# AdaLN block with linear attention and routed experts: gate folded into the shared down weights on POOL, split window reads, and more products of constants

**Trace summary.** The page is one execution under the profiler, slowest core; times in us unless marked ns, Lnnn a source line. Parts: engine busy times, 40 slices in busy tenths (PEclk is TensorE's granted clock), DMA queues, the critical chain, the costliest instruction groups (busy, mean ns, idle before and its releaser), DMA issues.

```text
span 113.0 us, 2643 instructions
## 1 busy us (share of the span) xinstructions
PE 98.6 (87%) x683; PEld 89.0 (79%) x683; DVE 78.5 (69%) x359; ACT 61.2 (54%) x174; POOL 63.4 (56%) x103
## 2 busy tenths in 40 slices
PE   5979998999999999999899659798799999999500
PEld 4469876998988999899879549687789999999400
DVE  0399769889889879699998973565456476667700
ACT  1424358777673877377336923665557866752100
POOL 7825993993227473852663471036607746766760
PEclk9995579999999999999999985999999999999996
DMA  2995769999941230330123594068889801101100
GB/s 62 199 300 165 210 235 283 365 310 420 406 200 70 76 137 5 140 128 12 70 76 140 146 312 173 0 171 266 265 219 280 260 9 34 46 24 33 46 1 0
DMA packets 11878, 17.78 MB, mean 157 GB/s; under 512 B 1529, under 2 KB 9996, under 8 KB 11608
## 3 DMA queue, kind: packets, MB, share of 16 engines
q1 hardware_dynamic: 9736, 13.20, 36.6%
q0 software_dynamic: 1760, 4.21, 10.3%
q10 hardware_dynamic: 368, 0.20, 1.3%
HBM read 10.77 MB, written 6.25 MB: 151 GB/s over the span
## 4 chain that ended last, share of the span: by engine, by line
PE 68%; DMA 12%; DVE 4%; issue 4%; SPq 3%; ACT 2%; POOLq 1%; POOL 1%
PE bank L1521 17%; PE bank L1543 7%; DMA win<-table 7%; PE bank L1494 5%; PE bank L1481 5%; PE bank L1473 5%; PE bank L1380 4%; PE bank L1385 4%; DMA mods<-modin 3%; PE bank L1398 3%; PE bank L1345 3%; PE bank L1437 3%; PE bank L1509 2%; DMA table<-pay,pos 2%; PE bank L1411 2%
## 5 line engine op out<-in xcount | busy, mean ns | idle before, releaser
L1521 PE MATMUL bank<-xt,w_now 128*128 128x128 f32 x184 | 25.9, 288 | 0.0
L1521 PEld LDWEIGHTS bank<-xt,w_now 128*128 128x128 f32 x184 | 23.7, 202 | 0.3 <-issue 0.2
L389 POOL DMA_INDIRECT table<-pay,pos x16 | 16.1, 1008 | 13.1 <-DVE pos L931 8.9
L406 POOL DMA_INDIRECT out<-yg,number x18 | 17.7, 983 | 10.2 <-issue 5.2
L1045 DVE TENSOR_TENSOR acte<-bank,sge 128x256 f32<-128x256 f32 x23 | 9.7, 423 | 13.3 <-ACT sge L605 8.4
L1543 PE MATMUL bank<-wdn,acte 128*128 x92 | 14.6, 282 | 1.9 <-DVE outside L1038 0.8
L605 ACT ACTIVATE sge<-bank 128x256 f32<-128x256 f32 x23 | 8.9, 385 | 12.9 <-PE bank L1521 12.9
L590 ACT COPY w_now<-wgu 128x512 f32 x23 | 14.2, 624 | 1.3 <-issue 1.0
L1543 PEld LDWEIGHTS bank<-wdn,acte 128*128 128x128 f32 x92 | 12.1, 191 | 2.9 <-issue 2.7
L406 POOL DMA_INDIRECT out<-yg,win x5 | 4.9, 987 | 8.5 <-DVE yg L1062 6.8
L1494 PE MATMUL bank<-wdn,acts 128*128 128x128 f32 x64 | 8.8, 281 | 0.8 <-DVE acts L939 0.5
(11 more groups left out here) (168 smaller groups left out, 226.1 us busy)
## 6 DMA issues: line engine op xcount, KB each, us to landing
win<-table SPq DMA_DIRECT2D x23, 192.5 KB, 3.0
wgu<-w_gu SPq DMA_DIRECT2D x1, 2048.0 KB, 14.3
table<-fill SPq DMA_DIRECT2D x1, 1540.0 KB, 9.8
pay<-gb_all SPq DMA_DIRECT2D x2, 512.0 KB, 4.7
wdn<-w_down SPq DMA_DIRECT2D x1, 1024.0 KB, 15.1
x_all<-x SPq DMA_DIRECT2D x3, 256.0 KB, 5.9
gb_all<-gate_rows SPq DMA_DIRECT2D x1, 512.0 KB, 3.9
gabo<-gate_rows SPq DMA_DIRECT2D x1, 512.0 KB, 4.7
```

Of the source, the lines that this page charges most:

```text
L389: nc.gpsimd.indirect_dma_start(table, bass.IndirectOffsetOnAxis(pos[:, t:t + 1], 0), pay[:, t, lo:hi], None, element_offset=lo).then_inc(s ...
L406: nc.gpsimd.indirect_dma_start(out_rows, bass.IndirectOffsetOnAxis(at, 0), yg[:, v, :], None, bounds_check=NT * P - 1, oob_is_err=False).t ...
L1521: done = nc.tensor.matmul(bank[1 + v % 2][:, n * P:(n + 1) * P], w_now[k][:, n * P:(n + 1) * P], xt[:, k * P:(k + 1) * P], start=True, sto ...
```

**Starting point.**

| what | value |
|---|---|
| median of 3 runs | 115.32 us (114.02 to 116.23) |
| profiled execution, its own time | 114.83 us |
| its span in the profile | 113.0 us |
| busy PE / DVE / ACT / POOL | 98.6 / 78.5 / 61.2 / 63.4 us |
| share of the chain that ended last: PE, DMA | 68%, 12% |
| window reads (win<-table) | 23 of 192.5 KB, median 3.0 us to landing |

**Task.**

```python
x = L0_attn_x                                   # (8, 256, 128) f32
mod = (silu(c) @ wmod).reshape(8, 6, 1, -1)
sa, ca, ga, sb, cb, gb = ...                    # six rows of mod
ga = (2 * (ga >= 0) - 1) * max(abs(ga), 0.25)   # gb likewise
h = layernorm(x) * (1 + ca) + sa
# attention: q, k, v = h @ Wq, h @ Wk, h @ Wv; g = sigmoid(h @ Wg + bg)
# S = decay * S + (g k)(g v)^T ;  out_t = q_t S ;  y = out @ Wo + bo
x = x + ga * attention(h)
h = layernorm(x) * (1 + cb) + sb
# ffn: shared = swiglu(h, shared_gate, shared_up, shared_down)      F = 256
#      e = argmax(h @ gate_w.T) over 8 experts, score = sigmoid(max)
#      routed = swiglu(h * score, r_gate[e], r_up[e], r_down[e])
x = x + gb * (shared + routed)
```

**Change tried.** The gate gb of a batch is multiplied into the shared down weights by POOL (`shared_weights`), so that the product of `down` is already gated; VectorE's `gated` is gone and `base_of` adds x straight to the PSUM result. The row of the table is laid out anew (input, gate, number, base). A window is read in two parts: its input (128 floats), and the rest (257 floats), which only `gated_out` and `y_out` wait for. The base of the last batch is scattered apart from its other columns. SyncE holds the row numbers of twelve late windows ahead in place of four. `busy` uses seven products of 128 columns in place of four of 256, three more stand ahead of `spread`, and `spread` multiplies all 128 rows of `grow` (zeros below the first eight). The calls of every engine are put in a new order. The core of the diff:

```diff
-BASE, XS, GB, ID = 0, D, 2 * D, 3 * D
+XS, GB, ID, BASE = 0, D, 2 * D, 2 * D + 1
...
-        grow = sb("grow", [B, 3 * D])
+        grow = sb("grow", [P, 3 * D])
...
+            def inputs_read(v, at):
+                sp.dma_start(win[:, v, XS:GB], table[ds(at, P), XS:GB]).then_inc(win_in[v], 16)
+
+            def rest_read(v, at):
+                sp.dma_start(win[:, v, GB:ROW], table[ds(at, P), GB:ROW]).then_inc(rest_in[v], 16)
+
             for v in range(NE):
-                sp.dma_start(win[:, v, :], table[ds(early_at[v], P), 0:ROW]).then_inc(win_in[v], 16)
+                inputs_read(v, early_at[v])
+            for v in range(NE):
+                rest_read(v, early_at[v])
 
             sp.wait_ge(visits_ready, 1)
-            ahead = 4
-            rows_at = load_rows_at(NE, NE + ahead)
+            ahead = 12
+            rows_at = load_rows_at(NE, NE + 6) + load_rows_at(NE + 6, NE + ahead)
             sp.wait_ge(last_out, 16 * (B - EB) * TPB)
             for v in range(NE, NV):
-                sp.dma_start(win[:, v, :], table[ds(rows_at[v - NE], P), 0:ROW]).then_inc(win_in[v], 16)
+                inputs_read(v, rows_at[v - NE])
                 if v + ahead < NV:
                     rows_at += load_rows_at(v + ahead, v + ahead + 1)
+                if v == NE + 3:
+                    sp.wait_ge(base_out, 16 * TPB)
+                if v >= NE + 3:
+                    rest_read(v - 3, rows_at[v - 3 - NE])
+            for v in range(NV - 3, NV):
+                rest_read(v, rows_at[v - NE])
...
+            def shared_weights(b):
+                if b == 0:
+                    pool.wait_ge(shared_in, 32)
+                    pool.wait_ge(gb_all_in, 16)
+                if b >= 2:
+                    pool.wait_ge(shdown_done, b - 1)
+                nc.gpsimd.tensor_tensor(wdg[b % 2][:], wdn[:, SHD:].rearrange("p (f d) -> p f d", f=FB),
+                                        gb_all[:, b:b + 1, :].to_broadcast([P, FB, D]), ALU.mult).then_inc(wdg_ready, 1)
...
                 pool.wait_ge(pos_ready, b + 1)
                 pool.wait_ge(xs_ready, b + 1)
+                if b < B - 1:
+                    pool.wait_ge(base_ready, b + 1)
+                    scatter(b, 0, ROW, rows_out if b < EB else last_out)
+                else:
+                    scatter(b, 0, BASE, last_out)
+
+            def base_rows(b):
                 pool.wait_ge(base_ready, b + 1)
-                scatter(b, 0, ROW, rows_out if b < EB else last_out)
+                scatter(b, BASE, ROW, base_out)
...
-            def gated(b):
...
+            def base_of(b):
                 dve.wait_ge(shdown_done, b + 1)
-                nc.vector.tensor_tensor(shg[s][:].rearrange("p (t d) -> p t d", t=TPB),
+                nc.vector.tensor_tensor(pay[:, b * TPB:(b + 1) * TPB, BASE:BASE + D],
                                         bank[7][:, L:2 * L].rearrange("p (t d) -> p t d", t=TPB),
-                                        gb_all[:, b:b + 1, :].to_broadcast([P, TPB, D]), ALU.mult).then_inc(shg_ready, 1)
...
+                                        x1[:, b * TPB:(b + 1) * TPB, :], ALU.add).then_inc(base_ready, 1)
...
+            late(7)
             act_out(0)
-            late(7)
-            act_out(1)
             late(8)
             late(9)
+            act_out(1)
             late(10)
...
-                    nc.tensor.matmul(bank[4][:, 0:2 * P], onef[:, 0:P], onef[:], start=True, stop=True)
+                    nc.tensor.matmul(bank[4][:, 0:P], onef[:, 0:P], onef[:, 0:P], start=True, stop=True)
...
-                                            ident[0:B, 4 * h + b:4 * h + b + 1].to_broadcast([B, P]), grow[:, 0:D],
+                                            ident[:, 4 * h + b:4 * h + b + 1].to_broadcast([P, P]), grow[:, 0:D],
...
-                                                wdn[:, SHD + f * D:SHD + (f + 1) * D], start=(f == 0), stop=(f == FB - 1))
+                                                wdg[s][:, f, :], start=(f == 0), stop=(f == FB - 1))
...
-            busy(4)
+            busy(7)
             gate_logits()
             merge()
             t1(0)
             modulation(0)
             modulation(1)
+            busy(3)
             spread(0)
             spread(1)
```

More of the change, by code:

```diff
@@ L186, in adaln_block @@
         acts = [sb(f"acts{s}", [P, FB * L]) for s in range(2)]
-        shg = [sb(f"shg{s}", [P, L]) for s in range(2)]
+        wdg = [sb(f"wdg{s}", [P, FB, D]) for s in range(2)]
         win = sb("win", [P, NV, ROW])
@@ L204, in adaln_block @@
         gabo_in, gb_all_in, gb_in = sem("gabo_in"), sem("gb_all_in"), sem("gb_in")
-        rows_out, last_out, filled = sem("rows_out"), sem("last_out"), sem("filled")
+        rows_out, last_out, base_out, filled = sem("rows_out"), sem("last_out"), sem("base_out"), sem("filled")
         win_in = [sem(f"win_in{v}") for v in range(NV)]
+        rest_in = [sem(f"rest_in{v}") for v in range(NV)]
         stored = sem("stored")
@@ L411, in _ @@
             router_weights()
+            weights(0)
             rstd1_of(1)
+            rstd1_of(2)
             first_bias()
-            weights(0)
+            weights(1)
             residual(0)
-            rstd1_of(2)
             residual(1)
-            weights(1)
             weights(2)
             weights(3)
+            shared_weights(0)
+            rstd(0)
+            shared_weights(1)
+            rstd1_of(4)
             weights(4)
             weights(5)
+            rstd1_of(6)
+            rstd(1)
             residual(2)
-            rstd(0)
+            weights(6)
             residual(3)
-            rstd1_of(4)
-            rstd1_of(6)
             residual(4)
-            weights(6)
-            rstd(1)
             residual(5)
+            rstd(2)
+            shared_weights(2)
+            residual(6)
+            rows(0)
             weights(7)
-            rstd(2)
-            residual(6)
             rstd(3)
-            rows(0)
+            shared_weights(3)
             residual(7)
             rows(1)
+            shared_weights(4)
+            rows(2)
             rstd(4)
-            rows(2)
+            shared_weights(5)
             rstd(5)
@@ L444, in _ @@
             rows(4)
+            shared_weights(6)
             rstd(7)
             rows(5)
+            shared_weights(7)
             rows(6)
             rows(7)
+            base_rows(7)
             out_rows_of(0)
@@ L646, in _ @@
             xs_out(1)
+            shared_silu(1)
+            h2_out(2)
+            score_out(2)
+            h_out(5)
+            score2_out(2)
             shared_silu(2)
-            h_out(5)
+            xs_out(2)
             q_out(5)
@@ L762, in _ @@
         def _(dve):
+            nc.vector.memset(grow[:], 0.0).then_inc(zero_ready, 1)
             def stats1(b):
@@ L1066, in _ @@
             var1(0)
+            norm1(0)
             clamp(0)
-            norm1(0)
+            stats1(1)
             clamp(1)
-            stats1(1)
+            modulation_out(0)
+            decays(0)
             clamp(2)
-            modulation_out(0)
+            decays(1)
             clamp(3)
+            decays(2)
             modulation_out(1)
+            stats1(2)
+            stats1(3)
             moments1(1)
-            decays(0)
+            moments1(2)
             var1(1)
[L1078 to L1082, removed]
             moments1(3)
@@ L1106, in _ @@
             stats2(1)
+            masked(2)
+            moments2(1)
             norm1(4)
-            moments2(1)
-            masked(2)
             var2(1)
+            top_logit(0)
             norm1(5)
+            candidates(0)
+            norm1(6)
+            norm2(1)
+            best_of(0)
             attended(2)
-            norm2(1)
+            hot_of(0)
             stats2(2)
-            top_logit(0)
+            shared_act(0)
             moments2(2)
-            candidates(0)
+            masked(3)
             var2(2)
-            best_of(0)
-            shared_act(0)
-            hot_of(0)
+            top_logit(1)
+            sums_of(0)
+            candidates(1)
+            best_of(1)
             norm2(2)
-            sums_of(0)
-            masked(3)
-            gated(0)
-            norm1(6)
             base_of(0)
+            places(0)
+            hot_of(1)
+            pos_of(0)
+            sums_of(1)
+            shared_act(1)
             attended(3)
-            top_logit(1)
             stats2(3)
-            candidates(1)
+            masked(4)
             moments2(3)
-            shared_act(1)
-            places(0)
             var2(3)
-            pos_of(0)
-            best_of(1)
-            hot_of(1)
-            sums_of(1)
+            base_of(1)
+            top_logit(2)
+            places(1)
+            norm1(7)
             norm2(3)
-            gated(1)
-            masked(4)
-            base_of(1)
+            pos_of(1)
+            candidates(2)
             shared_act(2)
```

(107 more changed lines are left out.)

283 lines of the change are left out of this document (137 added, 146 removed).

**Forecast.** The prediction took TensorE to set the time in most of the kernel, slow or waiting at start, early tiles and late tiles. Gains of 1.8 + 1.4 + 1.5 = 4.7 us off 115.3 us gave 110.6 us, range 107.6 to 113.6 us.

**After the run.** The kernel now needs 1.4% less time.

The kernel after takes 114.09 us (median of 20 runs, 111.98 to 116.33) against 115.29 us before (median of 20, 113.33 to 116.25): 1.2 us less. The ratio is 0.9855, with a 95% interval of 0.9811 to 0.99. That is faster, by less than the 2% forecast, and the time lies above the range. Medians in this text take all runs, and ratios leave out those that took over 1.5% longer than the fastest of their kernel; the two can differ here, because the first 12 us go at different speeds from run to run, as the experiments show.

The account below looks back on a forecast made before the run.

Parts of the forecast that it names:

- the part ahead of the first window read: Early tiles: VectorE's gating leaves the chain, 0.4 us gained; the same product on POOL finds it half idle.
- The start: Start: constant products and a 128-row spread give 2.3 us if the clock holds; counted 1.8 us as VectorE is busy.
- The reads: Early and late window reads: smaller reads land sooner, about 1.0 us early and 1.5 us late.
- the transpose of the fifth early window: Early tiles: five reads of 64 KB ahead of the rest should land about 1.0 us sooner.
- that of the fourth late one: Late tiles: the fourth late read, which releases TensorE at 79.75 us, comes about 1.5 us sooner.
- The numbers of the late rows: Late tiles: with only the first acte ahead of them on VectorE, row numbers are done some 1.6 us sooner.
- the first late read: Late tiles: SyncE's loads of twelve row numbers ahead cost about 1 us more than those of four.

**Why the prediction was wrong.**

The forecast was 110.6 us, 4.7 us less than before; the kernel takes 114.09 us, 1.2 us less, and a ratio of 0.9855 is inside the 2% to which I gave a chance of 0.16.

**The main cause.** Behind its start the kernel gained almost nothing. In the profiles, the stretch from VectorE's first masked scores to the start of the last output scatter takes 93.11 us, before 93.30 us. The part of it behind the first window read became 2.6 us shorter. The part ahead of that read, in which I had counted a small gain, became 2.4 us longer, 49.62 us in place of 47.24 us, and took that back.

The larger share of the 2.4 us comes with the new order of the calls. With POOL's product of the shared down weights and the gate cut out of the kernel after (the gate of the shared part left out), the part ahead of the first read still took 48.74 us, 1.5 us more than before. The kernel before, with only the change's start and split reads and with its own order, took 47.35 us for it, from a start as late as that run's (masked scores at 16.15 and 16.34 us). TensorE, busy for all of the 20 us from 20 to 40 us before, idles for 1.5 us of them in the kernel after and for 1.7 us without the product, but for 0.05 us with the product added to the old order. Which of the moved calls do it was not tried, and stays open.

The smaller share is the product itself. In the kernel after it is worth 0.9 us between the two profiles, or 0.5 us beside the run whose start was as late (49.25 us, with the start of before put back). With the product cut out, the ratio went from 0.9855 to 0.9687, on 3 of 12 runs, and the lowest time from 111.98 to 110.86 us, but the median stayed (114.13 us). Added alone to the kernel before, it made the part ahead of the first read 49.59 us and the stretch to the last output scatter 94.56 us, 1.3 us more; the median was 116.35 us beside 115.13 us, with runs that overlap. It acts on VectorE: the 32 norms (the centred and scaled rows of the two layernorms) take 15.2 us after and 13.6 us without the product, before 11.6 us. A pair takes 0.60 us by itself and 1.44 us when it meets POOL's product and the addition of the residual behind it. The residual's additions do the same without the product (a pair of 1.45 us), and under the new order more of the norms meet them (9 of 32 in the run without the product, 6 before).

**The step that failed.** It is the part ahead of the first window read, counted as a gain of 0.4 us: gating on VectorE leaves the chain and "the same product on POOL, eight times, finds POOL half idle". The product was put at nothing because POOL had the time, and the new order of the calls there had no term at all. Together they measured 2.4 us of loss. POOL had the time, and VectorE paid for it: 6.1 us of work on POOL added 1.3 us to the norms in the kernel before, 5.9 us of work added 1.6 us in the new order, and the 3.4 us of VectorE's gating that went away were not what set the pace. The Trainium skill, "SBUF — State Buffer", section "Who interferes with whom", says that VectorE and GpSimd share one pair of ports to SBUF, that `tensor_scalar` can take the pair for a whole instruction, and that the other then blocks rather than slows. The norms are such operations, and their 1.44 us in place of 0.60 us agrees.

**The start** was put at 1.8 us. Its size was about right as a gain and wrong as something that comes every time. With the old start put back into the kernel after, the time rose to 116.17 us (ratio 1.0103), so the new start is worth 2.1 us by the medians. In a profile where the clock held, the spread took 2.05 us in place of 3.53 us and the masked scores came 2.8 us sooner than before; in the profile of the kernel after, the clock fell to 0.50 ahead of the spread and they came 0.4 us sooner; in two others, with products at half speed from the beginning to 12 us or more, 0.5 and 1.1 us later. The 20 runs of the kernel after fall into groups that fit these three starts: six took 111.98 to 113.03 us, and their median of 112.5 us is 2.8 us below the time before; five took 113.31 to 114.29 us, among them the profiled one; eight took 115.35 us or more, and one lies between. So even with the best start the kernel is 1.9 us above the forecast. I had also missed that VectorE's second clamp step now stands behind the statistics of batch 1 and so behind the load of x. In the profile after, x landed at 8.13 us and the spread began 1.15 us later than before. With that one line moved back the ratio was the same (0.9864), so it matters in single runs at most.

**The reads** were put at 1.0 + 1.5 = 2.5 us, and the stretch from the first window read to the last output scatter went from 46.06 to 43.49 us, 2.6 us. That the sum was met is partly luck. Counted from the first window read, the transpose of the fifth early window came 0.6 us sooner, not 1.0 us, and that of the fourth late one 2.6 us sooner. The numbers of the late rows were ready 2.9 us sooner, not 1.6 us, and the first late read then began 3.5 us behind them in place of 1.4 us, 2.1 us more and not 1 us. With four numbers ahead in the kernel after it was 2.4 us, as the read then waited for the last scatters to the table, and the whole stretch was 43.34 us beside 43.37 us with twelve, so the price did not reach the end. And in the profile before, the clock fell to 0.50 from 66.7 to 70.1 us; in the run with the product added to the kernel before, with whole reads and no such fall, the stretch took 44.97 us, so up to 1.1 us of the 2.6 us isn't the reads'. With whole windows read in the kernel after the stretch was 45.59 us and the time 117.22 us. The split is therefore worth 2.1 us there, and that run also spent 1.5 us waiting for the last batch's base, which only whole windows need ahead of the late reads. Nor does it pay in any order: with split reads in the old order of calls and four numbers ahead, the stretch was 48.40 us; TensorE waited for inputs and its clock fell to 0.50.

**The sum** in the profiles is 0.4 for the start, -2.4 for the part ahead of the first read and 2.6 for the part behind it, 0.6 us in all, against 1.8 + 0.4 + 2.5 = 4.7 us. A further small loss is that an earlier start is not passed on in full: the part ahead of the first read was 50.07 to 50.14 us in three profiles whose masked scores came by 13.4 us, and 49.25 to 49.62 us in three where they came at 14.8 us or later, all with the product and the new order. To the last output scatter only 0.2 to 0.4 us of this are left (93.44 to 93.48 us, against 93.11 and 93.28 us with late starts and split reads).

**What to carry to other kernels.**

A new order of calls is a change like any other and needs a term in the sum: here it cost more than the work that was moved. Before work is moved from VectorE to GpSimd, ask what VectorE does at those moments: half idle is no free time if the two engines hold each other up, and the price shows in the other engine's mean duration, not in GpSimd's share. An early or a late start of a pipeline is worth what the next bottleneck lets through, so follow one product from the start to the first stage that TensorE waits for. Splitting a read so that its urgent part lands first paid here only where the consumer's order fitted the pace at which the queue issues two reads for one, so look at both together.

**What the runs showed of the hardware.**

- **The granted clock does not tell of every slow start.** In one profile it stands at 1.00 all through the start while three products of constants take 1.63 us, where they take 0.92 us at full speed; in every profile with seven of them at the very start, these run slowly too (3.35 to 3.36 us). Compare durations of one shape before trusting the column. The Trainium skill, "TensorE: Matmul & The Clock Gate", section "Seeing it yourself", warns that the records of the clock's changes are unreliable on trn2, and "What's actually happening" there gives 1.2 GHz as the clock of an array that has been idle; both agree with durations that nearly double under a column of 1.00.
- **One and the same start goes three ways.** Five profiles of the kernel after and its variants with this start show half speed until 12 us or more (two), full speed with a fall to 0.50 at about 8.9 us (one), or full speed throughout (two); the first masked scores on VectorE then come at 15.7 to 16.3, 14.8 and 12.5 to 12.6 us. The 20 times of the kernel after spread over 4.35 us, and their mean granted clocks fit: 0.980 to 0.990 for the six of up to 113.03 us, 0.962 to 0.968 for the five from 113.31 to 114.29 us, and again 0.979 to 0.992 for seven of the eight of 115.35 us or more, though these are the slowest. Nine products of constants in place of seven gave six times within 2.4 us.
- **A 0.60 us pair of norms becomes 1.13 to 1.69 us** when it meets products or additions of 128x256 on GpSimd, which themselves keep their 0.7 us: VectorE was the one that waited.
